# Input products three pairs ahead, six more rows of partial sums, and two low parts moved to GpSimd, in a four-layer graph network

### What does this kernel compute?

```python
h = relu(layernorm(x)); x = x + L0(h)  # A = adj + I, normalized by its row sums
h = relu(layernorm(x)); x = x + L1(h)  # adj, normalized; then W.T, b
h = relu(layernorm(x)); x = x + L2(h)  # adj + I, normalized; then W.T, b, tanh
h = relu(layernorm(x)); x = x + L3(h)  # adj + I, normalized, plus x; then W, b, relu
# L0: h[:2048] @ weightr and h[2048:] @ weightd first (the input product),
#     then leaky_relu(A_norm @ that + bias)
```

### What was edited?

The first four pairs' transposes and input products are written out ahead of the loop, and from then on pair i+3 is transposed and multiplied during pair i. For that, the means, variances and roots of two pairs have tiles of their own, pair 1 has its own bank and its own place for its split parts, and VectorE copies each input product (`park_y0`) into the place in `g` that a later pair will fill; `weigh` reads it there. The first two pairs of `x` and the input weights are loaded ahead of the matrix, and the weights are scaled in two halves. ScalarE makes the fp8 constant `ident2`, which GpSimd made before. Three units of partial sums run to row 20 instead of 18, with bursts of up to seven steps for the last six rows. In layer 0 GpSimd makes two of the low parts of T for three blocks. At the first block of layer 3, one slab is loaded ahead of the storing and loading of `x`.

```diff
+LEAD = 3
...
-                  (4, 1, 6, 18), (4, 0, 6, 18), (3, 0, 0, 18), (3, 1, 0, 18))
+                  (4, 1, 6, 18), (4, 0, 6, 20), (3, 0, 0, 20), (3, 1, 0, 20))
...
-        while len(steps) < BURST and u < len(UNITS) and at < min(UNITS[u][3], there):
+        while len(steps) < (BURST if j < T - 2 * LEAD else BURST + 1) and u < len(UNITS) and at < min(UNITS[u][3], there):
...
-        x_pairs = slots[:, 1:3]
...
-        hT = slots[:, 5].rearrange("p a c -> p (a c)").bitcast(F16) \
-            .rearrange("p (s k b n) -> p s k b n", s=2, k=KT, b=2)
+        def hT_of(i):
+
+            first = part(6 * CW, KT * C) if i == 1 else slots[:, 5].rearrange("p a c -> p (a c)")
+            return first.bitcast(F16).rearrange("p (s k b n) -> p s k b n", s=2, k=KT, b=2)
+
+        def x_pair(i):
+            return slots[:, 0 if i == 2 else 1 + i % 2]
+
+        def y0_parked_at(i):
+
+            return g[:, 2 * i + 2:2 * i + 4].rearrange("p j h c -> p (j h c)").bitcast(F32)
...
-            sp.dma_start(x_pairs[:, 0], x_in_pairs[0]).then_inc(x_pair_in[0], 16)
+            for i in range(2):
+                sp.dma_start(x_pair(i), x_in_pairs[i]).then_inc(x_pair_in[i], 16)
+            for i, w in enumerate((wr, wd)):
+                sp.dma_start(w_in_raw[:, i], w.rearrange("(k p) n -> p k n", p=P)).then_inc(w_in_loaded, 16)
             for k in range(2 * T):
...
                 sp.dma_start(stage[:, k % STAGES, :],
                              adj[(k // 2) * P:(k // 2 + 1) * P, (k % 2) * (N // 2):(k % 2 + 1) * (N // 2)]) \
                     .then_inc(stage_in[k % STAGES], 16)
-                if k == 0:
-                    for i, w in enumerate((wr, wd)):
-                        sp.dma_start(w_in_raw[:, i], w.rearrange("(k p) n -> p k n", p=P)).then_inc(w_in_loaded, 16)
                 if k == 2:
-                    sp.dma_start(x_pairs[:, 1], x_in_pairs[1]).then_inc(x_pair_in[1], 16)
+                    sp.dma_start(x_pair(2), x_in_pairs[2]).then_inc(x_pair_in[2], 16)
...
                     if layer > 1 or i > 0:
                         store_x(*before, 0)
                     more(1)
+                    if layer == 3 and i == 0:
+                        more(2)
                     if layer > 1 or i > 0:
                         store_x(*before, 1)
                     load_x(layer, i, 0)
-                    more(2)
+                    if layer < 3 or i > 0:
+                        more(2)
                     load_x(layer, i, 1)
...
-            pool.wait_ge(ident_made, 1)
-            pool.tensor_tensor(ident2[:, :], ident[:, :], ident[:, :], ALU.add, saturate=False).then_inc(pool_step, 1)
-            pool.wait_ge(pool_step, 2)
...
+            pool.wait_ge(power_made, 1)
             rsqrt_var(0)
+            rsqrt_var(1)
+            pool.wait_ge(ident2_made, 1)
             for j in range(T):
-                if j > 0 and j % 2 == 0 and j // 2 + 1 < T // 2:
-                    rsqrt_var(j // 2 + 1)
+                if j > 2 and j % 2 == 0 and j // 2 + LEAD < T // 2:
+                    rsqrt_var(j // 2 + LEAD)
+                if j == 0:
+                    rsqrt_deg(0)
                 pool.wait_ge(a8_made, 2 * j + 2)
                 q = j % CT
                 at = a8[:, j % H // CT, j // H, j, q * P:(q + 1) * P]
                 pool.tensor_tensor(at, at, ident2[:, :], ALU.subtract, saturate=False).then_inc(diag_added, 1)
-                if j < 2 or j % 2:
+                if j % 2:
                     rsqrt_deg(j)
                 if j == 0:
-                    rsqrt_var(1)
+                    rsqrt_var(2)
+                if j in (1, 3):
+                    rsqrt_var(3 + j // 2)
...
+            def t_low_last(b):
+
+                for k, src, turn in ((1, t_one(b), 5), (5, g_low[:, :, P:C], 6)):
+                    to = t_of_pair(b)[:, T_PLACE[k]]
+                    pool.wait_ge(t_hi, 6 * b + turn)
+                    pool.wait_ge(t_lo, 6 * b + turn - 1)
+                    pool.tensor_tensor(to[:, :, 1, :], src, to[:, :, 0, :], ALU.subtract).then_inc(t_lo, 1)
+
             for ch in range(STREAMED):
                 remove_diagonal(ch)
...
             rsqrt(1)
+            t_low_last(0)
             load_behind(4)
...
             spill_plain(2)
+            t_low_last(1)
             rsqrt(4)
...
             rsqrt(5)
+            t_low_last(2)
             remove_diagonal(7)
...
-            pe.wait_ge(w_in_made, 1)
+            transpose_h(1)
             input_product(0)
-            for i in range(T // 2):
-                if i > 0:
-                    pe.wait_ge(g0_made, weighed(2 * i + 1))
-                    if i + 1 < T // 2:
-                        transpose_h(i + 1)
+            input_product(1)
+            pe.wait_ge(g0_made, weighed(0))
+            stream(0)
+            transpose_h(2)
+            input_product(2)
+            pe.wait_ge(g0_made, weighed(1))
+            stream(1)
+            transpose_h(3)
+            partial_burst(1, bursts[1])
+            input_product(3)
+            for i in range(1, T // 2):
+                pe.wait_ge(g0_made, weighed(2 * i + 1))
                 for b in range(2):
                     j = 2 * i + b
                     if j == T - 1:
                         break
-                    if i == 0:
-                        pe.wait_ge(g0_made, weighed(j))
-                        if b == 1:
-                            transpose_h(1)
                     stream(j)
+                    if i + LEAD < T // 2:
+                        if b == 0:
+                            transpose_h(i + LEAD)
+                        else:
+                            input_product(i + LEAD)
                     if j == T - 2:
                         stream(T - 1)
                         pe.wait_ge(maxes_part_made, 2)
                         nc.tensor.transpose(input_bank[0:4, 0:P], maxes_part[:, :], ident[:, :]).then_inc(maxes_turned, 1)
                     partial_burst(j, bursts[j])
-                    if b == (i == 0) and i + 1 < T // 2:
-                        input_product(i + 1)
...
-                    if (c, j) in ((0, 22), (1, 26)):
+                    if (c, j) in ((0, 24), (1, 28)):
...
             act.wait_ge(tiny_made, 1)
+            act.wait_ge(ident_made, 1)
+            nc.scalar.activation(ident2[:, :], ident[:, :], ACT.Identity, bias=tiny[:, 0:1], scale=2.0, saturate=False) \
+                .then_inc(ident2_made, 1)
+            copy_hT(0)
             for j in range(T):
                 if j == T - CT:
                     act.wait_ge(partial_copied, last_parked + 1)
                 convert(j, 0)
+                if j > LEAD and j % 2 and (j - 3) // 2 + LEAD < T // 2:
+                    copy_hT((j - 3) // 2 + LEAD)
                 convert(j, 1)
-                if j % 2 == 0:
-                    copy_hT(j // 2)
+                if j < LEAD:
+                    copy_hT(j + 1)
...
-            def norm_pair(i):
-
-                tiles = x_pairs[:, i % 2]
-                dve.wait_ge(x_pair_in[i % 2], 16 * (i // 2 + 1))
-                moments(tiles, 2)
-                V.tensor_scalar(radicand[:, 2:4], mv[:, 0:2, 1], LN_EPS, H_SCALE ** -2, ALU.add, ALU.mult) \
+            def var_pair(i):
+
...
-            def weigh(j, n):
+            def park_y0(i):
+
+                dve.wait_ge(y0_done, i + 1)
+                V.tensor_copy(y0_parked_at(i), bank_in(i)[:, :]).then_inc(y0_parked, 1)
...
+                if 0 < j < T - 1:
+                    dve.wait_ge(y0_parked, i + 1)
+                    y0 = y0_parked_at(i)
+                else:
+                    dve.wait_ge(y0_done, i + 1)
+                    y0 = input_bank
...
-            norm_pair(0)
-
+            var_pair(0)
+            var_pair(1)
+            scale_pair(0)
             dve.wait_ge(w_in_loaded, 16 * 2)
             V.tensor_reduce(wmax_part[:, 0:1], w_in_raw.rearrange("p w k n -> p (w k n)"), AX.X, ALU.max,
                             apply_absolute_value=True).then_inc(wmax_part_made, 1)
+            scale_pair(1)
             dve.wait_ge(wmax_turned, 1)
-            V.tensor_reduce(maxes_row[0:1, :], partial_bank[0:1, 0:P], AX.X, ALU.max).then_inc(wmax_row_made, 1)
+            V.tensor_reduce(maxes_row[0:1, :], bank[0][0:1, 0:P], AX.X, ALU.max).then_inc(wmax_row_made, 1)
+            lower_pair(0)
             dve.wait_ge(wmax_made, 1)
             after(V.tensor_scalar(wmax[:, 0:1], wmax_all[:, :], -2.0 * C * 2.0 ** -15, 1e-30, ALU.mult, ALU.max))
             after(V.reciprocal(wmax[:, 1:2], wmax[:, 0:1]))
             after(V.tensor_scalar(wmax[:, 1:2], wmax[:, 1:2], C / 2, None, ALU.mult))
-            after(V.tensor_scalar(w_in[:, :, 0], w_in_raw[:, :], wmax[:, 1:2], None, ALU.mult))
-            V.scalar_tensor_tensor(w_in[:, :, 1], w_in_raw[:, :], wmax[:, 1:2], w_in[:, :, 0],
-                                   ALU.mult, ALU.subtract).then_inc(w_in_made, 1)
-            dve.wait_ge(h_made, 1)
```

(136 more changed lines are left out.)

8 lines of the change are left out of this document (5 added, 3 removed).

### Where does the old version spend its time?

How to read it: one execution, slowest core, us unless ns; L and a number is a source line. 1 busy time by engine, 2 the same in 40 slices (tenths; PEclk the granted TensorE clock), 3 DMA queues, 4 the chain that set the end, 5 groups by cost and what they waited for, 6 DMA issues and landing times.

```text
span 937.1 us, 11794 instructions
## 1 busy us (share of the span) xinstructions
PE 909.9 (97%) x4614; PEld 454.0 (48%) x4614; DVE 518.9 (55%) x1102; ACT 327.3 (35%) x455; POOL 145.7 (16%) x179
## 2 busy tenths in 40 slices
PE   4899999999999999999999999999999999999997
PEld 2455455445444454545545454554545444554544
DVE  4555444447898966675846346373655652333416
ACT  5777777743553222131312225142333410010101
POOL 2112222133223001020111021222110100000000
PEclk9999999999999999999999999999999999999999
DMA  9999999977775765634452376566565298666431
GB/s 369 388 376 378 380 376 379 389 248 278 288 254 200 299 225 218 252 123 170 154 223 95 128 276 221 180 227 203 181 223 158 58 319 318 181 214 190 161 109 45
DMA packets 83366, 221.48 MB, mean 236 GB/s; under 512 B 21360, under 2 KB 60784, under 8 KB 62832
## 3 DMA queue, kind: packets, MB, share of 16 engines
q1 hardware_dynamic: 73616, 183.52, 55.5%
q0 software_dynamic: 5888, 33.56, 9.3%
q10 hardware_dynamic: 3808, 3.67, 1.2%
HBM read 159.91 MB, written 56.62 MB: 231 GB/s over the span
## 4 chain that ended last, share of the span: by engine, by line
PE 70%; DMA 14%; DVE 7%; ACT 5%; issue 2%; POOL 1%; ACTq 0%; SPq 0%; DVEq 0%
PE bank L890 58%; DMA arena<-in_adj 13%; PE bank L840 7%; PE bank L718 4%; ACT field L954 3%; DMA field<-s_slabs 1%; DVE stats L1125 1%; DVE arena L1308 1%; ACT arena L1004 1%; DVE field L1358 1%; DVE arena L1379 1%; DVE field L1362 1%; DVE arena L1324 1%; POOL root L633 0%; ACT field L1019 0%
## 5 line engine op out<-in xcount | busy, mean ns | idle before, releaser
L890 PE MATMUL bank<-field 128*128 128x512 fp8e4 x2688 | 585.0, 379 | 2.1 <-DMA field<-s_slabs 1.0
L890 PEld LDWEIGHTS bank<-field 128*128 128x128 f16 x2688 | 262.5, 98 | 315.4 <-DMA field<-s_slabs 1.5
L718 PE MATMUL bank<-field 128*128 128x512 fp8e4 x1024 | 231.4, 384 | 1.1 <-DVE field L1172 1.1
L718 PEld LDWEIGHTS bank<-field 128*128 128x128 f16 x1024 | 101.0, 99 | 117.0 <-issue 5.0
L954 ACT ACTIVATE field<-arena,tiny 128x2048 fp8e4<-128x2048 f32 x64 | 128.1, 2001 | 50.8 <-DMA arena<-in_adj 50.7
L1411 DVE TENSOR_TENSOR arena<-bank,arena 128x512 f32<-128x512 f32 x48 | 32.9, 690 | 155.3 <-PE bank L890 108.5
L1058 ACT ACTIVATE arena<-arena,pooled_unit 128x512 f16<-128x512 f32 x47 | 32.6, 718 | 172.0 <-DVE arena L1411 107.8
L1050 ACT COPY arena<-bank 128x512 f32<-128x512 f32 x36 | 20.4, 582 | 186.8 <-PE bank L890 186.8
L1416 DVE SCALAR_TENSOR_TENSOR arena<-arena,pooled_unit 128x512 f16<-128x512 f32 x47 | 34.3, 751 | 65.6 <-ACT arena L1058 65.6
L1004 ACT ACTIVATE arena<-arena,ln_bias,ln_scale 128x256 f32<-128x256 f32 x88 | 45.6, 589 | 69.1 <-DVE ln_bias L1336 69.1
L840 PE MATMUL bank<-slots,arena 128*128 128x256 f16 x576 | 67.0, 273 | 0.7 <-DVE arena L1526 0.7
(11 more groups left out here) (112 smaller groups left out, 553.2 us busy)
## 6 DMA issues: line engine op xcount, KB each, us to landing
arena<-in_adj SPq DMA_DIRECT2D x64, 1024.0 KB, 6.9
field<-s_slabs SPq DMA_DIRECT2D x60, 1024.0 KB, 5.6
s_slabs<-field POOLq DMA_DIRECT2D x24, 1024.0 KB, 4.4
arena<-x_between_layers SPq DMA_DIRECT2D x24, 512.0 KB, 5.2
x_between_layers<-arena SPq DMA_DIRECT2D x22, 512.0 KB, 3.3
s_slabs<-field SPq DMA_DIRECT2D x4, 1024.0 KB, 5.0
raw_blocks<-field SPq DMA_DIRECT2D x4, 1024.0 KB, 9.4
field<-raw_blocks SPq DMA_DIRECT2D x4, 1024.0 KB, 6.5
```

What stands on the lines that cost most here:

```text
L718: done = nc.tensor.matmul(bank_[:, :], g[:, j, s, c * P:(c + 1) * P], columns(ch, j), start=(first and s == 0), stop=(last and s == 1))
L890: done = nc.tensor.matmul(bank[BANK_OF[k]][:, :], t_at(layer, b)[:, T_PLACE[k], q, h, :], rhs[:, CHUNKS[layer - 1][b] * CT + q, :], start= ...
```

### What were the times without the change?

| what | before |
| --- | --- |
| median of 3 runs | 940.17 us (938.57 to 941.94) |
| the profiled execution's own time | 939.1 us |
| its span | 937.1 us |
| TensorE matmuls (PE) | 909.9 us busy, 97% |
| VectorE (DVE) | 518.9 us, 55% |
| ScalarE (ACT) | 327.3 us, 35% |
| GpSimd (POOL) | 145.7 us, 16% |
| DMA, mean rate | 236 GB/s, 221.48 MB |

### What happened to the run time?

Change in run time: +0.76%.

The changed kernel takes 946.65 us (median of 6 runs, 945.87 to 948.32) against 939.65 us of the kernel before, now with 6 runs. The ratio is 1.0076, with a 95% interval of 1.0058 to 1.0095: slower by 7.0 us. The profiled execution took 948.3 us, its span is 946.7 us.

The account below looks back on a forecast made before the run. The prediction took TensorE to bound the kernel (909.9 of 937.1 us busy), and DMA as well in the reading. Gains of 1.2 + 1.0 + 0.3 = 2.5 us gave 937.6 us, between 934.3 and 940.8 us.

Parts of the forecast that it names:

- The data come no sooner: End of the matrix reading: last conversion ends at 199.74 us, last weighing at 203.21 us; TensorE's lead cannot bring data earlier.
- The gap at pair 1: Two input products and their transposes move into TensorE's 4.11 us gap at 32.44 us; the first stream starts slightly earlier.
- only the data and TensorE were held to set the pace: In the matrix reading DMA bounds as well: from 100 to 140 us its share is 1.00 and TensorE idles 1.4 us.
- The lead gives back only 1.2 us: At the last pair TensorE is 1.6 us late; one step, 0.4 us, is lost, leaving 1.2 us to win.
- The slab ahead of x, 1.0 us: At the start of layer 3, loading a slab ahead of x should end a wait of 1.0 us.
- the 0.3 us for VectorE's lighter work: Low parts on GpSimd relieve VectorE in a stage where TensorE hardly waits; given 0.3 us.
- The side on which it could go wrong: GpSimd's low parts, 7.3 us ahead of layer 0's loads: if half reaches TensorE and 1.2 us is won, about 942.6 us.

### Why was the prediction wrong?

I predicted 937.6 us, between 934.3 and 940.8 us, with a chance of 0.10 for slower. The changed kernel takes 946.65 us, 7.0 us more than before.

**The main cause** has two parts, both in the 200 us in which the matrix is read. One: at the start, half rows of the matrix are converted too late. Two pairs of x and the weights are loaded ahead of it, so that the first conversion starts at 10.65 instead of 7.81 us; and ScalarE has copies of TensorE's transposes ahead of conversions: with the matrix loaded first it stood 4.39 us for one of them, with a half row ready behind it. As there are only three buffers for the matrix, each late conversion is a late request, and the DMA engines run short: 307 and 361 GB/s in the first 15 and the next 20 us, against 343 and 405 GB/s before. The other: VectorE copies a finished partial sum ahead of the work for the pair three ahead, which closes a loop of up to 13.1 us a pair. TensorE's transposes come late by it, and ScalarE's conversions stand behind them, 12.4 us in all between 45 and 200 us.

With both mended and the rest of the change kept, the kernel took 939.98 us, a ratio of 1.0004 to the kernel before. With the start alone mended it took 943.83 us, with VectorE's order alone mended 943.93 us. By the ratios the start is worth 0.37 to 0.51% (3.5 to 4.8 us) and the order 0.21 to 0.35% (2.0 to 3.3 us), depending on whether the other is mended. Each figure is uncertain by some 0.3%. So it is shown that the two together make up the loss, and that the start costs time either way. The order costs time with the start mended, while its 0.21% with the start as changed is within the noise. Which of the two is larger is not shown. Behind the gap of 6.66 us ahead of pair 1, TensorE also ran for a time at the lower of its two levels (1.2 instead of 2.4 GHz): its granted clock from 35 to 60 us was 0.81, against 0.97 before; with the start mended it was 1.00 there (0.91 or 1.00 from 15 to 35 us, against 0.95 before), so its price is part of the start's and was not measured apart.

**"The data come no sooner" was taken as "the data come no later."** This is the step that failed first. I took the last conversion, at 197.74 us, as given, since the DMA share was 1.00, and counted only what TensorE would do with it. In the changed kernel it starts at 209.04 us. The prediction gave no term to the 768 KB (the second pair of x and both input weights) that the change loads ahead of the matrix. The total bytes are equal, but the requests of the matrix depend on its conversions, and a stream whose DMA share is 0.97 to 0.99 from 35 to 180 us has little slack to regain what its first microseconds lose. With nothing but this load order put into the kernel before, the time rose by 4.6 us to 944.00 us: the first conversion came 3.3 us later, the ninth 5.7 us and the last 8.0 us later.

**The gap at pair 1 was to be filled, and TensorE to start earlier.** The gap grew from 4.11 to 6.66 us, and the first stream started at 19.01 instead of 17.84 us. TensorE did do more work ahead of it, but the weighing of pair 1 came later, at 38.3 instead of 32.4 us, as it needs both rows of that pair converted.

**In the middle, only the data and TensorE were held to set the pace.** The prediction gave VectorE's new order no term and did not follow it. With a copy at the head of the list that waits for TensorE's first burst, everything behind it up to the next weighing, some 7.2 us, became part of the chain from one pair to the next: 5.8 us from the stream to the end of the burst, and 7.2 us to the weighing, make the measured 13.1 us. TensorE waited 0.8 us in every such pair. Over the ten pairs from 53 to 182 us the mean was 12.9 us, against 12.3 us a pair before. The Trainium skill says in "TensorE: Matmul & The Clock Gate" (Architectural detail) that ScalarE and VectorE take their instructions strictly in order. The traces agree: VectorE stands 5.16 us for one partial sum, though the next operation has its input 2 us before that wait ends, and ScalarE stands 4.39 us for one set of transposes with a half row ready behind it in the kernel with only the start reordered.

**The lead gives back only 1.2 us.** That the lead is worth little held: in the kernel with both defects mended it, with the rest of the change, moved the time by a ratio of 1.0004 (0.9982 to 1.0026). Whether there are 1.2 us in it can't be told from that. The traces, one execution each, point to it: from the start of the last conversion to the end the kernel before takes 739.4 us and the kernel with both mended 737.4 us, and the last conversion starts at 197.74 and 197.94 us. These 2.0 us are near the 1.2 + 1.0 us forecast for the lead and the slab.

**The slab ahead of x, 1.0 us.** The wait is gone in the changed kernel, as forecast. With it, the six rows and GpSimd's low parts alone on the kernel before the time was 939.71 us, a ratio of 0.9988 with an interval of 0.9964 to 1.0012; a gain of 1.0 us (0.1%) is within that and not shown. Nor are the 0.3 us for VectorE's lighter work, which were not measured apart.

**The side on which it could go wrong** was sought at GpSimd, whose low parts would make it 942.6 us. Each of these operations took 1.42 or 1.44 us and not 1.21 us, but the run of those parts alone, at most 0.12% slower by its interval, rules out a loss of that size there. The time was on that side for another reason.

### What carries over to other kernels?

When a stage is bound by DMA and fed through a small ring of buffers, look first at what a change puts ahead of the first requests and ahead of the instruction that frees a buffer: what is lost there may not be regained, even where the total bytes are equal. Here a lag of 5.7 us at the ninth half row was not; one of 2.0 us was, in one execution. When work is moved ahead, write down the new order on every engine and look for an instruction that waits for TensorE standing in front of one that TensorE or the ring waits for. Even periods with the same short wait in each of them are a sign of a closed loop; here the data arrived with more scatter. And a restored load order proves nothing until the trace shows that the conversions are early again: here two attempts only moved the gap.

### What was not expected of the hardware?

Time lost by the DMA engines at the start survived the whole reading: with only the first loads reordered, the lag is 5.7 us at the ninth conversion and 8.0 us at the last, at a DMA share of 0.98 or 0.99 from 35 to 180 us. The table load of ScalarE took 1.28 us in the kernel before and lay between the arrival of the first half row (6.52 us) and its conversion (7.81 us); the changed kernel does it at 1.56 us, behind the making of a constant, while nothing else waits. The Trainium skill gives in "ScalarE: Activation LUTs" (What ACT_TABLE_LOAD costs) about 1283 ns for the load itself, and about 2.66 us together with the drain at every switch to a different set. The trace agrees on the load, and the conversion starts right at its end, so only the 1.28 us count here. The gain of those 1.28 us is lost in the changed kernel, as the first half row then comes at 10.65 us.
